# Cross attention in a decoder kernel: the second shift between the products with values and with ones, remainder sums and values' copies on ScalarE, value bias through the output weights

## Chip, cores and metric

The kernel runs on one core of a Trainium2 chip. The metric is device time in microseconds of one execution, as the median of three runs. Engines: TensorE (PE; its weight loads are listed as PEld), VectorE (DVE), ScalarE (ACT), GpSimd (POOL) and SyncE (SP).

## What is computed

Two decoder layers on 32 sequences of 128 tokens with 128 channels. Layer 0 is self attention with rotary positions, cross attention to a context of 32 x 128 x 96, and a mixture of experts; layer 1 is causal attention, latent attention over the context and a second mixture of experts. The change bears on layer 0's cross attention, with 16 heads of 8 channels, and in two details on the other attentions:

```python
x = x + _L0_xattn_ref(_layernorm(x, axis=-1), ctx_768, L0_xattn_Wq, L0_xattn_bq, ...)

def _L0_xattn_ref(query, key_value, Wq, bq, Wk, bk, Wv, bv, Wo, bo):
    NUM_HEADS = 16
    CLAMP = 10000.0
    ...
    q = (query @ Wq + bq).reshape(B, Nq, H, D).transpose(0, 2, 1, 3)
    k = (key_value @ Wk + bk).reshape(B, Nkv, H, D).transpose(0, 2, 1, 3)
    v = (key_value @ Wv + bv).reshape(B, Nkv, H, D).transpose(0, 2, 1, 3)
    attn = jnp.einsum('bhqd,bhkd->bhqk', q, k) * scale
    attn = jnp.clip(attn, -CLAMP, CLAMP)
    attn = jax.nn.softmax(attn, axis=-1)
    attn = jnp.where(jnp.any(jnp.isnan(attn)), jnp.asarray(1.0 / Nkv, attn.dtype), attn)
    x = jnp.einsum('bhqk,bhkd->bqhd', attn, v).reshape(B, Nq, Cq)
    return x @ Wo + bo
```

## The kernel before

The program is a chain of phases, each a block in which every engine runs its own list of instructions; semaphores order them between engines. Phase 0 (`attention`) does the self attention of all 32 batches and then the cross attention of all 32, as one pipeline without a break between. Phase 1 is the first mixture of experts, phase 2 the causal attention (`attention` again), phase 3 all of the rest.

Batches are taken in groups of four. Once a group: layer statistics on DVE (step `mo`, L693, L697), their inverse root on POOL (`rs`), the normalised rows on ACT (`ln`, L592), transposes of the rows (`x`, L508) and of the context (`c`, L515) on PE, each split into a rounded part on ACT (`xh`, `ch`) and a remainder on DVE (`xl` L701, `cl` L709; `cs` L705 sums the keys), the projections of keys, queries and values on PE (`k`, `q`, `v`, L391 to L393, three products each), the copies of keys and queries out of their bank on ACT (L576), rounded parts on ACT (`kh`, `qh`, L585), remainders on POOL (`kl`, `ql`, L784), sums of these remainders on DVE (`ks`, `qs`, L714; they are only looked at for values that are not finite) and the values with their bias on DVE (`v`, L679, four instructions).

Once a batch, in the cross stage: scores with queries on the partitions, for two units of heads at a time (`s0`, `s1`, L422), and the negated maximum over the keys on DVE (`m0`, `m1`, L630), for the batch two ahead; a clip of these maxima on POOL (`mc`, L811), their transposes on PE (`m`, L467) and a copy on ACT (`m`, L564), for the batch one ahead; scores with keys on the partitions (`T`, L437 to L442), a clip of each half on DVE (`x0`, `x1`, L636), the shift of each half by the maxima as a product on PE (`f0`, `f1`, L454) and an exponential of each half on ACT (`e0`, `e1`, L557); for the batch one back the products of the probabilities with the values and with ones (`w`, L488, 16 and 16), which give numerator and denominator side by side in one bank, reciprocal and product on DVE (`n`, L656, L660); and for the batch two back the output projection on PE (`y`, L501) and its addition to x on DVE (`a`, L722). The bank of the products with values and ones is also that of the transposed maxima; projections, transposes and the output projection share another.

The order in each engine's list is written out by hand in a table, a line of steps for each engine and stage. A step `name^lead` is one of a group, in the turn of the batch that lies `lead` before that group's first; other steps come in each turn. Where self and cross steps fall into the same turn, they are merged by their relative place in the two lines. These are the cross stage's lines:

```python
"PE": "T s0 k^3 m y x^4 f0 w q^3 f1 s1 c^4 v^3",
"ACT": "m xh^4 kh^3 e0 q^3 qh^3 e1 ch^4 ln^5 k^4",
"DVE": "cs^3 cl^3 x0 mo^7 a x1 m0 xl^4 n m1 qs^1 ks^2 v^3",
"POOL": "kl^1 ql^1 mc q1 q0 km bo^2 rs^5",
```

Self and causal attention weigh values and ones in one pass, from `values_sums`, where a column of ones stands behind the values of each head.

Of the kernel before, what the change touches and what calls it, by code (L numbers as in the profile page):

```python
# [20 lines left out]
P = 128  # L21
B, D, DC = 32, 128, 96
H, DH = 16, 8
GB = 4
# [89 lines left out]
def load_setup(nc, x, weights, cols, rows, consts, later, sb, sem, ready, routed):  # L114

    with ExitStack() as ctx:
# [29 lines left out]
        def _(pool):  # L146
# [14 lines left out]
            for v in sb["v_sums"]:  # L161
                for j in range(U):
                    pool.memset(v[:, :, j:H:U, HALF * (j % 2) + DH], 1.0)
# [77 lines left out]
def attention(nc, phase, kinds, sb, bank, context=None, x_ready=None):  # L241
# [8 lines left out]
    def of_group(G):  # L250
        return kinds[G // NG]
# [42 lines left out]
    AHEAD = {"T": 0, "f0": 0, "f1": 0, "y": -2, "s0": 2, "s1": 2, "m": 1, "w": -1, "e0": 0, "e1": 0, "x0": 0, "x1": 0,  # L294
             "m0": 2, "m1": 2, "n": -1, "a": -2, "mc": 1, "q0": 1, "q1": 1, "km2": 2, "km": 3}

    def steps(engine):


        for n in range(-10, NBT + 2):  # L300
            found = []
            for number, k in enumerate(kinds):
                order = ORDERS[k][engine].split()
                for place, step in enumerate(order):
                    name, _, lead = step.partition("^")
                    first = n + int(lead) if lead else n + AHEAD[name]
# [17 lines left out]
    turns, sums = count("POOL", ("kt", "qt")), count("DVE", ("ks", "qs"))  # L324

    with ExitStack() as ctx:
# [9 lines left out]
        if "cross" in kinds:  # L336
            ctx_in = buf("ctx_in", [P, GB, DC])
            c_hi, c_lo = buf("c_hi", [DC, GT], F32R), buf("c_lo", [DC, GT], F32R)
# [27 lines left out]
        heads_read, shares_done = sem("heads_read"), sem("shares_done")  # L366

# [21 lines left out]
        def _(pe):  # L389
            def split_matmul(out, l, r):  # L390
# [79 lines left out]
            def weigh(n):  # L470
# [4 lines left out]
                if one_pass(n):  # L475
                    out = HEADS.rearrange("p (t a c) -> p t a c", a=2, c=32)
                    for j in range(U):
                        for u in range(U):
                            mm = pe.matmul(out[rows_of(u), :, j // 2, :], V_SUMS[(n // GB) % 2][:, n % GB, U * u + j, :],
# [4 lines left out]
                for of, c in ((lambda u, j: V[(n // GB) % 2][:, n % GB, U * u + j, :], 0),  # L484
                              (lambda u, j: head_ones[:, j, :], P)):
                    for j in range(U):
# [44 lines left out]
            for step, i in steps("PE"):  # L531
# [10 lines left out]
                elif step == "w":  # L542
                    weigh(i)
                elif step == "x":
# [7 lines left out]
        def _(act):  # L552
# [50 lines left out]

            for step, i in steps("ACT"):
                if step in ("e0", "e1"):
                    exps(i, int(step[1]))
                elif step == "m":
# [16 lines left out]
        def _(dve):  # L624
# [47 lines left out]
            def values(G):  # L672
# [3 lines left out]
                for j in range(U):  # L676
# [1966 lines left out]
```

## Time and profile before

| | us |
|---|---|
| median of three runs | 1313.14 |
| lowest, highest | 1307.62, 1318.99 |
| profiled execution | 1306.53 |
| its span, first to last instruction | 1304.4 |
| TensorE busy in the span | 1079.9 (83%) |
| VectorE | 949.6 (73%) |
| ScalarE | 674.6 (52%) |
| GpSimd | 797.1 (61%) |

The shares are means over stages with different limits: the cross stage's first clip starts at 262.0 us and its last at 504.9. A row of a timeline gives the start in us from the span's start, the duration in us, the engine, the line, the operation, out<-in by the program's names, how many instructions are merged into the row, and in brackets how long the engine stood idle before it and who ended that.

### The profile page before, as it was taken

The numbers are of one execution on the slowest core, as the hardware profiler recorded it, in microseconds if no ns is written. First come the engines' busy times: TensorE is split into PE (matmuls) and PEld (weight loads), VectorE is DVE, ScalarE is ACT, GpSimd is POOL, SyncE is SP. The second block draws the span as 40 slices with busy tenths as digits, with TensorE's granted clock in tenths as the row PEclk, the third lists the DMA queues.
The fourth block names the chain that finished last, engine by engine and source line by source line (L and its number), as shares of the span: only waits on it lengthen the run. The fifth ranks groups of instructions, "written<-read, shape, count | busy, mean of one in ns | idle before, by whom it ended". The sixth has DMA issues, their size and how long they took to land. (4 is left out here: it accounts for less than half of the span.)

```text
span 1304.4 us, 31319 instructions
## 1 busy us (share of the span) xinstructions
PE 1079.9 (83%) x11009; PEld 807.4 (62%) x11009; DVE 949.6 (73%) x2308; ACT 674.6 (52%) x1306; POOL 797.1 (61%) x895
## 2 busy tenths in 40 slices
PE   1799998888888887699978999994699888299992
PEld 0466665555555555566644666663598887299992
DVE  3598887479999996666644777775599976566764
ACT  2345554334455543345534655654789755166661
POOL 4788885535655651444436767762878687675662
PEclk9999999569999998699996999997799999599996
DMA  9930000000000000000000000000001001367765
GB/s 345 381 130 2 2 2 7 9 15 16 16 16 16 16 10 2 1 1 1 1 1 1 2 3 3 2 3 14 19 8 30 5 26 38 117 197 233 224 213 199
DMA packets 51705, 75.79 MB, mean 58 GB/s; under 512 B 13134, under 2 KB 31699, under 8 KB 51296
## 3 DMA queue, kind: packets, MB, share of 16 engines
q1 hardware_dynamic: 43488, 61.09, 14.7%
q0 software_dynamic: 4544, 8.47, 1.8%
q10 hardware_dynamic: 3520, 4.23, 0.9%
q8 instruction: 90, 1.47, 0.4%
q14 instruction: 63, 0.52, 0.1%
HBM read 40.89 MB, written 31.70 MB: 56 GB/s over the span
## 5 line engine op out<-in xcount | busy, mean ns | idle before, releaser
L630 DVE TENSOR_REDUCE maxes<-bank 128x8 f32<-128x1024 f32 x192 | 233.6, 1217 | 46.8 <-PE bank L422 45.5
L557 ACT ACTIVATE self_probs<-bank 128x1024 f32<-128x1024 f32 x128 | 129.1, 1022 | 45.7 <-PE bank L454 45.3
L788 POOL TENSOR_TENSOR self_k_hi_m<-self_kq_hi,const 128x512 fp32r<-128x512 f32 x64 | 66.5, 1038 | 73.4 <-ACT self_kq_hi L585 73.4
L1540 POOL DMA_INDIRECT returned<-relu_y,relu_slots x78 | 81.0, 1039 | 47.3 <-DVE relu_y L1512 32.8
L564 ACT ACTIVATE self_neg_max<-bank 128x512 fp32r<-128x512 f32 x64 | 38.2, 597 | 135.6 <-PE bank L467 135.6
L1458 ACT ACTIVATE relu_hidden<-bank,cols 128x256 f32<-128x256 f32 x156 | 74.1, 475 | 44.1 <-PE bank L1427 41.0
L1435 PE MATMUL bank<-relu_w_tiles,relu_hidden 128*128 128x128 f32 x624 | 95.0, 275 | 0.0
L1435 PEld LDWEIGHTS bank<-relu_w_tiles,relu_hidden 128*128 128x128 f32 x624 | 83.4, 192 | 0.0
L636 DVE TENSOR_SCALAR bank<-bank 128x1024 f32<-128x1024 f32 x64 | 78.2, 1224 | 3.3 <-PE bank L442 3.2
L2422 POOL DMA_INDIRECT routed<-latent_rows,latent_place_i x64 | 62.6, 978 | 24.4 <-issue 22.2
L454 PE MATMUL bank<-self_neg_max,const_r 32*128 32x512 f32 x256 | 63.7, 488 | 8.8 <-DVE bank L636 5.7
L1314 POOL TENSOR_TENSOR ffn_hidden<-ffn_product,ffn_gate 128x512 f32<-128x512 f32 x32 | 40.9, 1278 | 43.4 <-ACT ffn_gate L1072 35.5
L788 POOL TENSOR_TENSOR self_q_hi_m<-self_kq_hi,const 128x512 fp32r<-128x512 f32 x64 | 66.5, 1040 | 0.2 <-PE bank L454 0.2
L788 POOL TENSOR_TENSOR self_q_lo_m<-self_kq_lo,const 128x512 fp32r<-128x512 f32 x64 | 66.5, 1039 | 0.2 <-issue 0.2
L467 PE MATMUL bank<-ident,maxes 128*128 128x128 f32 x384 | 66.1, 297 | 0.5 <-POOL maxes L811 0.3
L557 ACT ACTIVATE causal_probs<-bank 128x1024 f32<-128x1024 f32 x64 | 63.7, 1022 | 3.6 <-PE bank L454 2.2
L467 PEld LDWEIGHTS bank<-ident,maxes 128*128 128x128 f32 x384 | 43.5, 147 | 33.1 <-issue 26.7
L422 PE MATMUL bank<-self_k_hi_m,self_kq_hi 32*128 32x512 f32 x256 | 60.3, 460 | 4.0 <-DVE maxes L630 2.6
L437 PE MATMUL bank<-self_q_hi_m,self_kq_hi 32*128 32x512 f32 x256 | 33.9, 506 | 34.5 <-ACT self_probs L557 32.8
L788 POOL TENSOR_TENSOR causal_q_lo_m<-causal_kq_lo,const 128x512 fp32r<-128x512 f32 x32 | 33.5, 1047 | 44.8 <-PE bank L454 44.7
L1425 PE MATMUL bank<-relu_s_hi,relu_w_hi 128*128 128x256 f32 x156 | 57.2, 367 | 1.0 <-DVE relu_s_lo L1488 0.9
L2399 POOL TENSOR_TENSOR latent_inverse<-latent_norms_kept,latent_power 128x6 f32<-128x6 f32 x32 | 42.6, 1331 | 13.9 <-DVE latent_norms_kept L2073 13.9
(409 smaller groups left out, 3523.4 us busy)
## 6 DMA issues: line engine op xcount, KB each, us to landing
relu_w_tiles<-in_w_ffn SPq DMA_DIRECT2D x39, 512.0 KB, 3.9
routed<-blank SPq DMA_DIRECT2D x1, 19760.0 KB, 61.4
relu_slots<-routed SPq DMA_DIRECT2D x39, 130.0 KB, 3.1
x_all<-in_x SPq DMA_DIRECT2D x8, 256.0 KB, 8.3
x_before<-x_all SPq DMA_DIRECT2D x8, 256.0 KB
relu_w_tiles<-returned SPq DMA_DIRECT2D x4, 512.0 KB, 8.0
latent_mask_rows<-returned ACTq DMA_DIRECT2D x4, 512.0 KB, 8.5
self_ctx_in<-in_ctx SPq DMA_DIRECT2D x8, 192.0 KB, 2.4
```

The source lines that it names most:

```text
L422: mm = pe.matmul(s_bank(u), kq_hi[QUERY][(n // GB) % 2][rows_of(u), batch_cols(n)], k_hi_m[n % 2][rows_of(u), :, :], start=not causal, sto ...
L454: mm = pe.matmul(t_bank(u), cr[rows_of(u), C_ONES + u * P:C_ONES + (u + 1) * P], neg_max[n % 2][rows_of(u), :], start=False, stop=True, sk ...
L467: mm = pe.transpose(OM[:, j * P:(j + 1) * P], maxes[n % 2][:, j * P:(j + 1) * P], sb["ident"][:, :])
L557: act.activation(probs[n % 2][:, 2 * pair:2 * pair + 2, :, :].rearrange("p u j q -> p (u j q)"), T[:, 2 * pair * GT:(2 * pair + 2) * GT], ...
L630: dve.tensor_reduce(out.rearrange("p j u -> p u j"), S.rearrange("p (u j k) -> p u j k", u=2, j=U), AX.X, ALU.max, negate=True).then_inc(m ...
L636: dve.tensor_scalar(t, t, CLAMP / scale, -CLAMP / scale, ALU.min, ALU.max).then_inc(clipped, 1)
L788: pool.tensor_tensor(out[n % 2][:, :, :], src[(n // GB) % 2][:, batch_cols(n)].bitcast(F32).unsqueeze(1).broadcast_to([P, U, P]), slots.un ...
L1425: pe.matmul(out, w_hi[t % 2][:, of], s_hi[t % 2][:, :], start=True, stop=False)
L1435: mm = pe.matmul(YT[t % 2][b][:, 0:P], hidden[i % C1][:, b * P:(b + 1) * P], w_tile[t % NW][:, F1 + c * P:F1 + (c + 1) * P], start=c == 0, ...
L1458: act.activation(hidden[i % C1][:, :], HT[i % 2][:, 0:TT], ACT.Relu, bias=sb["cols"][:, bass.ds(r + (COL_RELU + c), 1)]).then_inc(hidden_d ...
L1540: pool.indirect_dma_start(returned[:, :], bass.IndirectOffsetOnAxis(ap=slots[t % NX][:, b, P:P + 1].bitcast(I32), axis=0), y[t % NY][:, b, ...
L2422: pool.indirect_dma_start(routed[:, :], bass.IndirectOffsetOnAxis(ap=place_i[u % 3][:, k, b:b + 1], axis=0), rows[G % 4][:, k, n % GB, :], ...
```

## The change

In the cross stage:

- PE: step `w` is split into `wv` (products with values) and `ws` (with ones). The second shift `f1` stands between them, and the projection of the queries `q` behind `ws`.
- ACT: the second exponential `e1` stands ahead of the copies `q` and `qh` of the queries. ACT gets the two sums of remainders, in the turn of a group's third batch behind `e1`, as copies with an accumulated output, and the copy of the values, a plain copy in one instruction.
- DVE: without the two sums and the values. The statistics `mo` stand behind the second clip `x1` in place of ahead of `a`. A dash in the table keeps the relative place of the steps around it.
- The bias of the values is no longer added to each value. As the weights of a softmax sum to one, it passes through the output weights as a constant row: one product on PE at the start of phase 0, added by DVE to the output bias. PE and DVE wait for one another there, and the addition of the output bias on POOL waits for it.
- The tiles of values are laid out so that the head of 8 channels stands at the start of every 32 columns, and the 32 weight columns are a window that starts 24 columns per head later (cross) or 32 less 16 for odd heads (self, causal). With this the values of self and causal attention are written by one instruction on DVE in place of four, and their columns of ones by two memsets in place of eight.

```diff
-        "PE": "T s0 k^3 m y x^4 f0 w q^3 f1 s1 c^4 v^3",
+        "PE": "T s0 k^3 m y x^4 f0 wv f1 ws q^3 s1 c^4 v^3",
...
-                for of, c in ((lambda u, j: V[(n // GB) % 2][:, n % GB, U * u + j, :], 0),
-                              (lambda u, j: head_ones[:, j, :], P)):
-                    for j in range(U):
-                        for u in range(U):
-                            mm = pe.matmul(OM[rows_of(u), c:c + P], of(u, j), probs[n % 2][:, u, j, :],
-                                           start=j == 0, stop=j == U - 1)
+                for j in range(U):
+                    for u in range(U):
+                        pe.matmul(OM[rows_of(u), 0:P], V[(n // GB) % 2][:, n % GB, u, (32 - DH) * j:(32 - DH) * j + 32], probs[n % 2][:, u, j, :],
+                                  start=j == 0, stop=j == U - 1)
+
+            def weigh_ones(n):
+                for j in range(U):
+                    for u in range(U):
+                        mm = pe.matmul(OM[rows_of(u), P:2 * P], head_ones[:, j, :], probs[n % 2][:, u, j, :],
+                                       start=j == 0, stop=j == U - 1)
                 mm.then_inc(weighted, 1)
...
+            def sum_lo(G, i):
+                act.wait_ge(lo_done, remainders[("kl", "ql")[i], G])
...
+                act.activation(summed[:, :], kq_lo[i][G % 2][:, :].bitcast(F32), ACT.Copy,
+                               accum_out=sb["lo_sums"][:, c:c + 1]).then_inc(lo_summed, 1)
+
+            def values(G):
+                act.wait_ge(projected, projections["v", G])
+                if of_group(G - 2) == "cross":
+                    act.wait_ge(weighted, GB * G - GB)
+                act.activation(V[G % 2][:, :, :, :].rearrange("p b u (j c) -> p b (u j) c", c=32)[:, :, :, 0:DH],
+                               PB.rearrange("p (b h d) -> p b h d", b=GB, h=H), ACT.Copy).then_inc(pb_read, 1)
...
+            if "cross" in kinds:
+                c = ATT["cross"] * P
+                pe.matmul(OM[:, 0:P], sb["cols"][:, COL_V0:COL_V0 + 1].broadcast_to([P, P]), sb["w_out"][:, c:c + P],
+                          start=True, stop=True).then_inc(bias_made, 1)
+                pe.wait_ge(bias_added, 1)
...
+            if "cross" in kinds:
+                dve.wait_ge(bias_made, 1)
+                c = ATT["cross"] * P
+                bias_row = sb["rows"][:, c:c + P]
+                dve.tensor_tensor(bias_row, OM[:, 0:P], bias_row, ALU.add).then_inc(bias_added, 1)
```

Where the instructions stand, first on TensorE (PE) in the turn of a group's second batch, from the first shift (`self_neg_max,const_r`) to the first product of the values' projection (`w_hi,self_c_hi`; `self_x_hi` and `self_x_lo` are the queries' projection, `self_k_hi_m` the scores). Before:

```order
L454 MATMUL bank<-self_neg_max,const_r 128x512 x2
L488 MATMUL bank<-self_probs,values 32x128 x16
L488 MATMUL bank<-self_probs,head_ones 32x128 x16
L391 MATMUL bank<-self_x_hi,w_hi 128x512
L392 MATMUL bank<-self_x_lo,w_hi 128x512
L393 MATMUL bank<-self_x_hi,w_lo 128x512
L454 MATMUL bank<-self_neg_max,const_r 128x512 x2
L422 MATMUL bank<-self_k_hi_m,self_kq_hi 128x512 x2
L391 MATMUL bank<-w_hi,self_c_hi 128x128
```

The same place after the change:

```order
L462 MATMUL bank<-self_neg_max,const_r 128x512 x2
L495 MATMUL bank<-self_probs,values 32x128 x16
L462 MATMUL bank<-self_neg_max,const_r 128x512 x2
L501 MATMUL bank<-self_probs,head_ones 32x128 x16
L399 MATMUL bank<-self_x_hi,w_hi 128x512
L400 MATMUL bank<-self_x_lo,w_hi 128x512
L401 MATMUL bank<-self_x_hi,w_lo 128x512
L430 MATMUL bank<-self_k_hi_m,self_kq_hi 128x512 x2
L399 MATMUL bank<-w_hi,self_c_hi 128x128
```

The second shift has moved ahead of the products with ones, and between the queries' projection and that of the values, which use one bank, only the scores are left.

On VectorE (DVE) in the same turn, from the first clip (`bank<-bank`) to the first clip of the next turn. Before:

```order
L636 TENSOR_SCALAR bank<-bank 128x1024
L693 BN_STATS self_stats<-x_all 128x6 x4
L697 BN_AGGR self_mean_var<-self_stats 128x2 x4
L722 TENSOR_TENSOR x_all<-bank,x_all 128x128
L636 TENSOR_SCALAR bank<-bank 128x1024
L630 TENSOR_REDUCE maxes<-bank 128x2x4
L656 RECIPROCAL self_recip<-bank 128x128
L660 TENSOR_TENSOR self_o_t<-bank,self_recip 128x128
L630 TENSOR_REDUCE maxes<-bank 128x2x4
L679 TENSOR_TENSOR values<-bank,rows 128x16x8 x4
L636 TENSOR_SCALAR bank<-bank 128x1024
```

The same place after the change:

```order
L670 TENSOR_SCALAR bank<-bank 128x1024
L747 TENSOR_TENSOR x_all<-bank,x_all 128x128
L670 TENSOR_SCALAR bank<-bank 128x1024
L724 BN_STATS self_stats<-x_all 128x6 x4
L728 BN_AGGR self_mean_var<-self_stats 128x2 x4
L664 TENSOR_REDUCE maxes<-bank 128x2x4
L690 RECIPROCAL self_recip<-bank 128x128
L694 TENSOR_TENSOR self_o_t<-bank,self_recip 128x128
L664 TENSOR_REDUCE maxes<-bank 128x2x4
L670 TENSOR_SCALAR bank<-bank 128x1024
```

The statistics have moved from behind the first clip to behind the second, and the values are gone.

The third place is on TensorE in the crossing from self to cross, in the turn of the self batch in which the first cross group is projected (`values_sums`: the products of the self batch; the rows end with the first product of the values' projection). Before:

```order
L422 MATMUL bank<-self_k_hi_m,self_kq_hi 128x512 x2
L391 MATMUL bank<-self_x_hi,w_hi 128x512
L392 MATMUL bank<-self_x_lo,w_hi 128x512
L393 MATMUL bank<-self_x_hi,w_lo 128x512
L479 MATMUL bank<-self_probs,values_sums 32x4x32 x16
L391 MATMUL bank<-w_hi,self_c_hi 128x128
```

The same place after the change:

```order
L430 MATMUL bank<-self_k_hi_m,self_kq_hi 128x512 x2
L488 MATMUL bank<-self_probs,values_sums 32x4x32 x16
L399 MATMUL bank<-self_x_hi,w_hi 128x512
L400 MATMUL bank<-self_x_lo,w_hi 128x512
L401 MATMUL bank<-self_x_hi,w_lo 128x512
L399 MATMUL bank<-w_hi,self_c_hi 128x128
```

The queries' projection has moved behind the products of the self batch.

## Rows read from the trace of the kernel before

**Rows 1.** Busy us (x count) of PE, PEld, DVE, ACT, POOL; clock; DMA; GB/s.
```profile
228.00:284.00 56.00, 47.13 (x352) 30.98 (x350) 31.72 (x64) 20.23 (x29) 20.77 (x25) 0.55 0.03 9
362.00:394.00 32.00, 26.26 (x392) 18.29 (x391) 30.31 (x48) 15.99 (x23) 19.49 (x26) 1.00 0.05 16
```

**Rows 2.** Timeline of VectorE in the cross stage: start, us, line, operation.
```profile
285.26 1.23 DVE L636 TENSOR_SCALAR bank<-bank 128x1024 f32<-128x1024 f32 x1 [0.25 <-PE bank L442]
...
369.36 1.22 DVE L636 TENSOR_SCALAR bank<-bank 128x1024 f32<-128x1024 f32 x1
370.49 0.86 DVE L693 BATCH_NORM_STATS2 self_stats<-x_all 128x6 f32<-128x128 f32 x4
...
372.03 1.22 DVE L636 TENSOR_SCALAR bank<-bank 128x1024 f32<-128x1024 f32 x1
...
377.35 0.89 DVE L679 TENSOR_TENSOR values<-bank,rows 128x128 f32<-128x128 f32 x4 [0.43 <-PE bank L393]
378.49 1.23 DVE L636 TENSOR_SCALAR bank<-bank 128x1024 f32<-128x1024 f32 x1 [0.25 <-PE bank L442]
...
380.96 1.22 DVE L630 TENSOR_REDUCE maxes<-bank 128x8 f32<-128x1024 f32 x1
382.32 0.96 DVE L656 RECIPROCAL self_recip<-bank 128x128 f32<-128x128 f32 x1
...
383.52 1.22 DVE L630 TENSOR_REDUCE maxes<-bank 128x8 f32<-128x1024 f32 x1
384.65 0.68 DVE L714 TENSOR_REDUCE lo_sums<-self_kq_lo 128x1 f32<-128x512 f32 x1
...
390.26 1.22 DVE L630 TENSOR_REDUCE maxes<-bank 128x8 f32<-128x1024 f32 x1
...
470.72 1.23 DVE L636 TENSOR_SCALAR bank<-bank 128x1024 f32<-128x1024 f32 x1 [0.25 <-PE bank L442]
```

**Rows 3.** Timeline of TensorE over the same group, slots 2 and 3.
```profile
372.13 1.08 PE L488 MATMUL bank<-self_probs,values 128*32 128x128 f32 x32
...
374.02 0.49 PE L391 MATMUL bank<-self_x_hi,w_hi 128*128 128x512 f32 x1
...
375.76 0.33 PE L391 MATMUL bank<-w_hi,self_c_hi 96*128 96x128 f32 x1
...
377.49 0.51 PE L437 MATMUL bank<-self_q_hi_m,self_kq_hi 32*128 32x512 f32 x4 [0.17 <-ACT self_probs L557]
...
379.87 0.50 PE L454 MATMUL bank<-self_neg_max,const_r 32*128 32x512 f32 x2 [0.38 <-DVE bank L636]
380.30 1.08 PE L488 MATMUL bank<-self_probs,values 128*32 128x128 f32 x32
381.20 1.06 PE L488 MATMUL bank<-self_probs,head_ones 128*32 128x128 f32 x32
382.18 0.50 PE L454 MATMUL bank<-self_neg_max,const_r 32*128 32x512 f32 x2
382.52 0.39 PE L422 MATMUL bank<-self_k_hi_m,self_kq_hi 32*128 32x512 f32 x2
383.89 0.51 PE L437 MATMUL bank<-self_q_hi_m,self_kq_hi 32*128 32x512 f32 x4 [0.98 <-ACT self_probs L557]
```

**Rows 4.** Timeline of ScalarE in slot 2: the queries out of their bank.
```profile
375.02 0.69 ACT L576 ACTIVATE self_full<-bank,cols 128x512 f32<-128x512 f32 x1 [1.75 <-PE bank L393]
```

**Rows 5.** Timeline of all engines near the stage's end, without sums of remainders.
```profile
489.24 1.22 DVE L630 TENSOR_REDUCE maxes<-bank 128x8 f32<-128x1024 f32 x1
...
492.57 1.08 PE L488 MATMUL bank<-self_probs,values 128*32 128x128 f32 x32
...
495.79 1.22 DVE L630 TENSOR_REDUCE maxes<-bank 128x8 f32<-128x1024 f32 x1
```

**Rows 6.** Timeline of TensorE in the crossing from self to cross.
```profile
223.07 1.08 PE L479 MATMUL bank<-self_probs,values_sums 128*32 128x128 f32 x32 [0.94 <-ACT self_neg_max L564]
...
236.23 1.69 PE L479 MATMUL bank<-self_probs,values_sums 128*32 128x128 f32 x32
```

More of the change, by code:

```diff
@@ L323, in attention @@
     rounded, remainders = count("ACT", ("kh", "qh")), count("POOL", ("kl", "ql"))
-    turns, sums = count("POOL", ("kt", "qt")), count("DVE", ("ks", "qs"))
+    turns, sums = count("POOL", ("kt", "qt")), count("ACT", ("ks", "qs"))
     with ExitStack() as ctx:
@@ L606, in _ @@
                     exps(i, int(step[1]))
+                elif step == "v":
+                    values(i)
+                elif step in ("ks", "qs"):
+                    sum_lo(i, "kq".index(step[0]))
                 elif step == "m":
@@ L675, in values @@
                     dve.wait_ge(weighted, GB * G - GB)
-                for j in range(U):
-                    at = lambda x: x.rearrange("p (u j d) -> p u j d", u=U, j=U)[:, :, j, :]
-                    tile, c = (V_SUMS, HALF * (j % 2)) if of_group(G) in ONE_PASS else (V, DH * j)
-                    op = dve.tensor_tensor(tile[G % 2][:, :, j:H:U, c:c + DH],
-                                           PB.rearrange("p (b u j d) -> p b u j d", b=GB, u=U, j=U)[:, :, :, j, :],
-                                           at(rows(G, R_VALUES)).unsqueeze(1).broadcast_to([P, GB, U, DH]), ALU.add)
-                op.then_inc(pb_read, 1)
+                dve.tensor_tensor(V_SUMS[G % 2][:, :, :, :].rearrange("p b u (j c) -> p b (u j) c", c=32)[:, :, :, 0:DH],
+                                  PB.rearrange("p (b h d) -> p b h d", b=GB, h=H),
+                                  rows(G, R_VALUES).rearrange("p (h d) -> p h d", h=H).unsqueeze(1)
+                                  .broadcast_to([P, GB, H, DH]), ALU.add).then_inc(pb_read, 1)
             def moments(G):
@@ L765, in add_bias @@
                 pool.wait_ge(xn_done, G + 1)
+                if of_group(G) == "cross":
+                    pool.wait_ge(bias_added, 1)
                 x = x_group(G)
@@ L1141, in _ @@
             act.wait_ge(mean_made, 1)
-            act.activation(v_mean[:, :], H1[0][:, 0:B], ACT.Identity, scale=1.0 / P, bias=sb["cols"][:, COL_V0:COL_V0 + 1])\
-                .then_inc(mean_copied, 1)
+            act.activation(v_mean[:, :], H1[0][:, 0:B], ACT.Copy, scale=1.0 / P).then_inc(mean_copied, 1)
             act.wait_ge(ready["ffn0"], 16)
@@ L2498, in decoder @@
                 "raw_ffn0": buf("raw_ffn0", [P, W_FFN0]),
-                "v": [buf(f"values{i}", [P, GB, H, 32]) for i in range(2)],
-                "v_sums": [buf(f"values_sums{i}", [P, GB, H, 32]) for i in range(2)],
+                "v": [buf(f"values{i}", [P, GB, U, P]) for i in range(2)],
+                "v_sums": [buf(f"values_sums{i}", [P, GB, U, P]) for i in range(2)],
                 "head_ones": buf("head_ones", [P, U, 32]),
```

27 lines of the change are left out of this document (14 added, 13 removed), and 4 rows, old and new, of the table ORDERS.

## Prediction

> **What bounds the kernel now.** I read first how busy each engine is in a stretch of the cross stage, then the vector engine's timeline over one group of four batches, then TensorE's over the same time, and last the place where the cross stage runs out of preparation. In the 32 us from 362 VectorE is busy for 30.31 us, TensorE for 26.26, ScalarE for 15.99 and GpSimd for 19.49, at a granted clock of 1.00 [rows 1]. So VectorE looks like the bound, and work taken from it should pay. The timelines say something narrower.
>
> I call the four batches of a group slots 1 to 4. A slot runs from one first clip to the next. In slot 3 the first clip starts at 378.49, the first shift at 379.87 (1.38 later), the products with the values at 380.30 (0.43 later), those with the ones at 381.20 (0.90), the second shift at 382.18 (0.98) and the scores at 382.52 (0.34) [rows 3]. The reciprocal starts at 382.32, 0.14 after the products' end at 382.18 [rows 2, 3]. The maximum before it began at 380.96; with the pitch of 1.13 that lies between a pair of wide VectorE instructions it would have let the reciprocal go at 382.09. So even here VectorE waits 0.23 for TensorE: the slot is a circle through both engines. It goes on from the reciprocal to the second maximum at 383.52, through GpSimd's clip of the maxima, the transposes and ScalarE's copy of them to the next products with the values, since these share a bank with the transposed maxima. From second maximum to second maximum it takes 390.26 - 383.52 = 6.74 with a remainder sum on VectorE in between (the sum at 384.65, 0.68 long) [rows 2]. Where the stage has no more sums, the same circle is closed from 489.24 to 495.79, in 6.55: the second maximum is followed by the products at 492.57 [rows 5]. A sum of 0.6 therefore costs 0.19 of the slot's time, because the other arc of the circle is right behind it.
>
> In slot 2 the projections decide. The queries' product starts at 374.02, ScalarE takes it out of the bank from 375.02 for 0.69, the values' product uses the same bank from 375.76, and the next key scores start at 377.49, held by the last exponential for 0.17 [rows 3, 4]; the next first clip is 1.00 behind them, at 378.49 [rows 2]. The eviction of the queries is hidden, as the second shift and the scores stand between.
>
> **The change part by part.** Times below are against the profiled execution of 1306.53 us (span 1304.4 and 2.1 around it), which is 6.6 under the median of 1313.14.
>
> *Second shift between the two products.* In a slot whose reciprocal waits for the products, the second shift now stands inside what it waits for. Its price by rows: from products to shift 0.98 where ones followed values in 0.90, and shift to products 0.43; 0.98 + 0.43 - 0.90 = 0.51 later for the reciprocal [rows 3]. What it gives: the second exponential and the next key scores come earlier. In slot 3 the key scores follow the second shift by 383.89 - 382.18 = 1.71, and the first clip follows them by 1.00. With the shift at 1.38 + 0.43 + 0.98 = 2.79 after the first clip, the next clip could go at 2.79 + 1.71 + 1.00 = 5.50. The circle through the reciprocal needs over 6.5, so this gain has nobody who waits for it.
>
> A rule of the Trainium skill bears on the price. TensorEngine Tiling (Array Packing), section "Tiling Modes", says that changing the tiling mode drains TensorE; the shift uses 32 rows by 128 columns, the products 128 by 32, so a slot has four such changes where it had two. The trace agrees: shift to scores, which keeps the shape, takes 0.34, shift to products 0.43. Without the drains the price would be 0.34 a slot and the forecast some 3 us lower; the sum goes by the rows' 0.51.
>
> *Remainder sums to ScalarE.* VectorE loses two of 0.68 in slots 3 and 4. By [rows 5] that is worth 6.74 - 6.55 = 0.19 in the two intervals behind them (bounds 0 and the sum's whole pitch of 0.6). On ScalarE they stand after both exponentials of slot 3, on an engine that is half idle [rows 1]: two of about 0.7 (nearest row: its eviction of as many elements, 0.69 [rows 4]). I cost them at nothing; if the cover fails, the next copy of the maxima waits behind them, at most 1.4 a group.
>
> *Values' copies to ScalarE, bias through the output weights.* The copy of 0.89 on VectorE at 377.35 lies in a wait for TensorE: the first clip behind it still waited 0.25 [rows 2]. Nothing is gained there. On ScalarE it is one instruction of about 0.7, read before the next use of the bank, so nothing is lost either (0 to 0.7 a group). In the self and causal stages four small adds become one: 0.89 against about 0.68 for 512 elements, at most 0.21 x 16 = 3.3; VectorE mostly has room there, I take 0.5 as gain. At the very start VectorE now waits for a product of TensorE before its first statistics: bounds 0.3 and 1.5, taken 1.0, as an eviction begins 1.00 after its product's start [rows 3, 4].
>
> *Statistics behind the second clip.* At 370.49 they filled a wait for the output projection [rows 2]; now the wait stays empty, and the maxima, the reciprocal and the second maximum of slot 2 come 1.3 later. That is hidden, as the values' product is later still.
>
> *Queries' product behind the ones.* In slot 2 the second clip starts at 372.03, so the second shift can go 1.38 later, at 373.41; the products with the values, started at 372.13, are done by 373.11. Products with ones 373.84, queries 374.82, eviction 1.00 behind at 375.82, values' product 0.74 behind at 376.56. That product lasts 377.49 - 375.76 - 0.17 = 1.56, so the key scores go at 378.12 in place of 377.49: slot 2 grows by 0.63. ScalarE's new order (second exponential ahead of the queries' eviction) takes the hold by the exponential away, and the eviction of the queries is late next.
>
> **The sum.** Per group: slot 2 +0.63; then from the first clip of slot 3 to its second maximum +0.51 (383.52 - 378.49 becomes 5.54); the intervals behind slots 3 and 4 each +0.51 - 0.19 = +0.32. Together +1.78. From 285.26 to 470.72, the same first clip six groups apart [rows 2], that makes 6 x 1.78 = 10.7. The last group has no projections; four intervals at +0.51, +0.32, +0.32, +0.51, and some 0.4 back where the last batches have no maxima and the earlier exponential counts: +1.3. In the crossing from self to cross the products of the last self batches (1.69 long) move ahead of the queries' product: +1.6; less up to 0.9, as ScalarE now copies the maxima there ahead of rounding the inputs, and TensorE had waited 0.94 for that copy [rows 6]; and +0.6 in the first slot 2: +1.3. Start +1.0, self and causal -0.5. 10.7 + 1.3 + 1.3 + 1.0 - 0.5 = +13.8. That is 1320.3 by the profiled execution and 1327 by the median: 1.05% slower. A measurement of this kernel can tell about 1% from no change.
>
> **The rivals.** (1) *VectorE is the bound and is relieved.* For it: 30.31 of 32 us busy. Then a group loses two sums of 0.6, and the earlier second shift (0.98 x 1 in slot 2, where the key scores waited for the exponential) counts too: about 2.2 a group over 7 groups, 15 us, 1298. Against it: the reciprocal's wait of 0.23 and the 6.55 without sums. It decides from the point where the products with ones end before VectorE is through with its maximum. 15%.
> (2) *The pieces cancel.* Slot 2 does not grow, since the eviction of the queries hides behind the scores, which are held by the later maximum anyway; the circle pays 0.34: about +0.64 a group, +4.5, and +2 at the edges: 1320. 17%, within 1%.
> (3) *The crossing keeps its clock.* From 228 to 284 the granted clock is 0.55, near the level of 1.2 GHz [rows 1], after TensorE had waited for others [rows 6]. If the new order closes such a wait, the 47 us of busy time shrink by up to half, of which I let 12 count: 1315. 5%, within 1%.
> (4) *The clock falls in the cross stage.* The slots get longer and TensorE's share falls from 26.26 of 32 to some 25; if a stretch of two groups runs at 1.2 GHz as the crossing does, some 15 us come on top: 1342. 8%. Against it: 1.00 over the whole stretch [rows 1].
>
> **How the numbers follow.** The forecast has 55%; its own range is 1319 to 1336, from the bounds of the sums (6 to 7 groups x 0.41 x 2), the drains (3) and the start and crossing (2 each). Half of it lies over 1% slower. With rival 4 that gives slower 0.40, and same 0.28 + 0.17 + 0.05 less rounding, 0.45; faster 0.15. The range leaves out rival 1 in its greater part and the end of rival 4: 1302 to 1341.
>
> **What would show it.** In the trace after: first clip to reciprocal in slot 3 from 3.83 to about 4.34; VectorE waiting for the products with ones before each reciprocal, half a microsecond or more; from second maximum to second maximum in slots 3 to 4 about 7.06; the key scores ready over a microsecond before the first clip uses them; the queries' product in slot 2 about 5.5 after the first clip, where it is 4.66. The forecast is wrong if the reciprocal doesn't wait, if slot 2 is under 9.1 long, or if a group takes under 30.8.

## The result, and the profile after

The changed kernel takes 1366.6 us (median of five runs, 1365.22 to 1384.24), the kernel before 1313.14: ratio 1.0425, 95% interval 1.0371 to 1.0479. It is slower, as forecast, but by four times as much: 1327 was predicted, with a range to 1341.

The profiled execution is the 1384.24 (span 1382.2), 77.7 over that of before; it is the longest of the five, the other four lie between 1365.22 and 1367.40. Where the 77.7 lie: the start +1.1; the pace of the first self groups +6.0 (it doesn't come from the change of the start: the run with the split alone, below, has the start of the kernel before and shows it too, and the run with four products has the changed start and does not); the crossing from the last normalisation of the self stage to the first clip +4.9 (84.9 to 89.8); the cross stage from the first of its first clips to the last of them +62.9 (241.6 to 304.5); all behind it +2.9. So the cross stage is the question.

The same windows as in [rows 1] and one more, over one group of the changed kernel; columns as there:

```profile
228.00:284.00 56.00, 43.87 (x341) 29.23 (x337) 26.38 (x52) 19.48 (x28) 19.92 (x24) 0.63 0.04 12
362.00:394.00 32.00, 28.35 (x289) 19.42 (x287) 19.54 (x29) 13.79 (x23) 14.44 (x19) 0.66 0.03 9
404.00:446.00 42.00, 36.04 (x391) 23.91 (x392) 28.39 (x41) 17.66 (x27) 19.33 (x25) 0.76 0.04 12
```

The granted clock is the share of its full speed at which TensorE was let run; it has two levels, 1.00 (2.4 GHz) and 0.50 (1.2 GHz), and a figure between them is a mean over a stretch. In the stretch that had 1.00 [rows 1] it is now 0.66. TensorE is busy for longer (28.35 for 26.26) with fewer products (289 for 392), and VectorE has gone from 30.31 busy of 32 us to 19.54: it waits now, for a TensorE that is slow. On the pages of the profile, the rows of granted clocks (tenths, 40 slices of the span; the kernel before first) and two groups of the changed kernel say the same:

```profile
PEclk9999999569999998699996999997799999599996
PEclk9999998568777777878999699999699999589996
...
L430 PE MATMUL bank<-self_k_hi_m,self_kq_hi 32*128 32x512 f32 x256 | 65.9, 505 | 30.5 <-DVE maxes L664 29.7
...
L690 DVE RECIPROCAL self_recip<-bank 128x128 f32<-128x128 f32 x32 | 30.6, 957 | 58.1 <-PE bank L501 58.1
```

The ninth to the seventeenth digit of the changed kernel, 687777778, are its cross stage; before, the stage was the ninth to the sixteenth, 69999999. TensorE's idle time ahead of the scores is 30.5 us, 29.7 of it ended by a maximum, and the reciprocals wait 58.1 us for the products with ones. The first of these groups on the page of the kernel before, where it had 4.0 us of idle time:

```profile
L422 PE MATMUL bank<-self_k_hi_m,self_kq_hi 32*128 32x512 f32 x256 | 60.3, 460 | 4.0 <-DVE maxes L630 2.6
```

Now the signs that the prediction named. VectorE of the changed kernel at full clock, from the second maximum of slot 2 to the first clip of slot 4:

```profile
334.03 1.22 DVE L664 TENSOR_REDUCE maxes<-bank 128x8 f32<-128x1024 f32 x1
336.25 1.23 DVE L670 TENSOR_SCALAR bank<-bank 128x1024 f32<-128x1024 f32 x1 [1.00 <-PE bank L450]
...
340.66 0.96 DVE L690 RECIPROCAL self_recip<-bank 128x128 f32<-128x128 f32 x1 [0.73 <-PE bank L501]
341.65 0.29 DVE L694 TENSOR_TENSOR self_o_t<-bank,self_recip 128x128 f32<-128x128 f32 x1
341.86 1.21 DVE L664 TENSOR_REDUCE maxes<-bank 128x8 f32<-128x1024 f32 x1
342.99 1.22 DVE L670 TENSOR_SCALAR bank<-bank 128x1024 f32<-128x1024 f32 x1
```

First clip to reciprocal is 340.66 - 336.25 = 4.41 (predicted 4.34, before 3.83 [rows 2]), with a wait of 0.73 for the products with ones. What TensorE does in the same slot, and in the same slot two groups later:

```profile
339.08 0.50 PE L462 MATMUL bank<-self_neg_max,const_r 32*128 32x512 f32 x2
339.51 1.08 PE L501 MATMUL bank<-self_probs,head_ones 128*32 128x128 f32 x32
340.52 0.50 PE L430 MATMUL bank<-self_k_hi_m,self_kq_hi 32*128 32x512 f32 x2
340.79 0.51 PE L445 MATMUL bank<-self_q_hi_m,self_kq_hi 32*128 32x512 f32 x4
...
343.22 0.50 PE L430 MATMUL bank<-self_k_hi_m,self_kq_hi 32*128 32x512 f32 x2 [1.45 <-DVE maxes L664]
...
419.62 1.08 PE L501 MATMUL bank<-self_probs,head_ones 128*32 128x128 f32 x32
...
423.33 0.67 PE L430 MATMUL bank<-self_k_hi_m,self_kq_hi 32*128 32x512 f32 x2 [1.46 <-DVE maxes L664]
...
426.12 1.94 PE L495 MATMUL bank<-self_probs,values 128*32 128x128 f32 x32
```

The key scores (L445) no longer wait: they start at 340.79 and, as forecast, are done over 1 us before the clip at 342.99 uses them. TensorE then stands still in one piece, 1.45 us, until the second maximum lets the scores (L430) go. Before, it waited 0.98 ahead of the key scores [rows 3]; the wait of 0.38 ahead of the first shift [rows 3] is there in both kernels (0.37 in this slot). In all TensorE now idles 1.60 us in this slot (6.74 long, 5.14 busy), for 1.37 before. Behind the second of these waits, 1.46 at 423.33, the products with values take 1.94 in place of 1.08. TensorE's clock in windows of 2 us over the second of these places:

```profile
420.00:422.00 2.00, 1.87 (x42) 1.17 (x30) 1.25 (x4) 1.91 (x5) 2.00 (x3) 1.00 0.35 131
422.00:424.00 2.00, 0.67 (x3) 0.29 (x4) 2.00 (x3) 0.18 (x2) 1.17 (x3) 0.87 0.00 0
424.00:426.00 2.00, 2.00 (x8) 1.46 (x8) 0.81 (x3) 0.60 (x1) 2.00 (x3) 0.50 0.00 0
426.00:428.00 2.00, 2.00 (x36) 1.40 (x34) 2.00 (x2) 1.02 (x1) 1.75 (x4) 0.50 0.03 8
```

From 1.00 to 0.50 right behind the idle piece. It comes back at about 430 and is lost again behind the next such wait (1.52 at 433.19). The third fall of the group, at 447 in slot 2, comes behind three shorter waits close together:

```profile
443.91 0.49 PE L430 MATMUL bank<-self_k_hi_m,self_kq_hi 32*128 32x512 f32 x2 [0.74 <-DVE maxes L664]
445.01 0.50 PE L399 MATMUL bank<-self_c_hi,w_hi 96*128 96x512 f32 x1 [0.60 <-DVE self_c_lo L740]
...
446.85 0.46 PE L514 MATMUL bank<-w_out,self_o_t 128*128 128x128 f32 x2 [0.43 <-ACT self_full L591]
```

The last two of these waits are as long in the kernel before, where the clock holds; in place of the first it has one of 0.41 ahead of the key scores. The first clips of this group start at 416.37, 423.10, 432.96 and 444.88, the next group's at 457.22: 40.85 us a group where it was 30.73, and the prediction's 32.5.

### The profile page after: what moved, and what is told of

It is laid out like the page before. It is cut to its first block and busy times, and to the rows that moved or that the text cites. A ratio compares the mean times of both kernels' runs of the same rounds, so it can differ in the third digit from the quotient of the medians.

```text
span 1382.2 us, 31284 instructions
## 1 busy us (share of the span) xinstructions
PE 1150.8 (83%) x11011; PEld 847.9 (61%) x11011; DVE 932.5 (67%) x2213; ACT 692.1 (50%) x1346; POOL 797.4 (58%) x889
## 5 line engine op out<-in xcount | busy, mean ns | idle before, releaser
L430 PE MATMUL bank<-self_k_hi_m,self_kq_hi 32*128 32x512 f32 x256 | 65.9, 505 | 30.5 <-DVE maxes L664 29.7
L462 PE MATMUL bank<-self_neg_max,const_r 32*128 32x512 f32 x256 | 74.2, 572 | 4.6 <-DVE bank L670 4.5
L475 PE MATMUL bank<-ident,maxes 128*128 128x128 f32 x384 | 71.1, 314 | 1.9 <-POOL maxes L841 1.8
L690 DVE RECIPROCAL self_recip<-bank 128x128 f32<-128x128 f32 x32 | 30.6, 957 | 58.1 <-PE bank L501 58.1
L841 POOL TENSOR_SCALAR maxes<-maxes 128x16 f32<-128x16 f32 x32 | 7.0, 218 | 107.6 <-DVE maxes L664 107.6
L475 PEld LDWEIGHTS bank<-ident,maxes 128*128 128x128 f32 x384 | 46.5, 155 | 35.9 <-issue 27.2
L1343 POOL TENSOR_TENSOR ffn_hidden<-ffn_product,ffn_gate 128x512 f32<-128x512 f32 x32 | 41.0, 1281 | 44.0 <-ACT ffn_gate L1102 34.1
L430 PEld LDWEIGHTS bank<-self_k_hi_m,self_kq_hi 32*128 32x128 f32 x256 | 27.5, 204 | 60.9 <-issue 49.4
L747 DVE TENSOR_TENSOR x_all<-bank,x_all 128x128 f32<-128x128 f32 x96 | 27.4, 285 | 55.0 <-PE bank L514 53.9
```

Of the source, the lines that this page charges most:

```text
L430: mm = pe.matmul(s_bank(u), kq_hi[QUERY][(n // GB) % 2][rows_of(u), batch_cols(n)], k_hi_m[n % 2][rows_of(u), :, :], start=not causal, sto ...
L462: mm = pe.matmul(t_bank(u), cr[rows_of(u), C_ONES + u * P:C_ONES + (u + 1) * P], neg_max[n % 2][rows_of(u), :], start=False, stop=True, sk ...
L475: mm = pe.transpose(OM[:, j * P:(j + 1) * P], maxes[n % 2][:, j * P:(j + 1) * P], sb["ident"][:, :])
L1343: pool.tensor_tensor(hidden_of(n, k)[:, :], product[j % 2][:, :], gate[j % 2][:, :], ALU.mult)\
```

## The experiments

The theory (A): the sum of the prediction holds at full clock, but the moved shift gathers TensorE's idle time into a wait ahead of the scores, and the clock falls behind it, up to three times a group. The rivals: the other moves make the slots long and the low clock is a symptom (B), both add (C), or the idle share of a slot counts, wherever it lies (D). "Group" in this table is the mean of six groups, from first clip to first clip of slot 3, in the profiled execution; "clock" is the granted clock from 362 to 394. Each ratio is to the kernel before as it ran beside that kernel (medians from 1312.46 to 1315.81).

| kernel | median us | ratio to before (95%) | group us | clock |
|---|---|---|---|---|
| before | 1313.14 | | 30.9 | 1.00 |
| changed | 1366.60 | 1.0425 (1.0371 to 1.0479) | 39.9 | 0.66 |
| changed, ones and queries' product ahead of the shift | 1337.13 | 1.0142 (1.0072 to 1.0211) | 34.4 | 0.93 |
| before, split and order of TensorE as changed | 1372.87 | 1.0411 (1.0340 to 1.0482) | 39.6 | 0.66 |
| changed, four products that nobody reads | 1337.00 | 1.0176 (1.0103 to 1.0248) | 34.1 | 1.00 |
| the same with two | 1343.22 | 1.0229 (1.0165 to 1.0292) | 34.7 | 0.92 |
| changed, statistics back | 1372.43 | 1.0430 (1.0340 to 1.0520) | 38.8 | 0.66 |
| the same, and ones ahead of the shift | 1319.71 | 1.0044 (1.0004 to 1.0084) | 31.5 | 0.89 |
| the same, and 0.6 us more in the circle | 1340.09 | 1.0237 (1.0204 to 1.0270) | 35.0 | 0.93 |
| sums, values and bias only | 1318.32 | 1.0014 (0.9978 to 1.0050) | 33.5 | 0.84 |
| changed, second maximum ahead of the reciprocal | 1371.08 | 1.0441 (1.0373 to 1.0508) | 39.8 | 0.66 |
| before, crossing filled | 1306.14 | 0.9969 (0.9942 to 0.9996) | 30.7 | 1.00 |

**The pair that decides.** Two kernels that differ by one exchange on TensorE. The first is the changed kernel with the statistics in their old place:

```diff
-        "DVE": "cs^3 cl^3 x0 - a x1 mo^7 m0 xl^4 n m1 - -",
+        "DVE": "cs^3 cl^3 x0 mo^7 a x1 m0 xl^4 n m1 - -",
```

> The changed kernel with the statistics back ahead of the output's addition, as before; all else as changed. Theory A: only one slot in four is touched, and the waits before the scores in the others stay, so the clock falls as before: 1350 to 1368. Rival B (the statistics behind the second clip delay the maxima and with them everything): a group falls by 1.3 us and more, the time to 1320 to 1340.

Measured: 1372.43, a little above A's range. The statistics' place does nothing for the time, and B falls for them. TensorE of this kernel behind the key scores of slot 3, then a window of some 40 us around it:

```profile
417.92 0.62 PE L430 MATMUL bank<-self_k_hi_m,self_kq_hi 32*128 32x512 f32 x2 [1.46 <-DVE maxes L664]
...
404.00:446.00 42.00, 36.14 (x408) 24.02 (x410) 27.28 (x39) 18.56 (x28) 18.22 (x23) 0.74 0.04 12
```

The second kernel adds the exchange:

```diff
-        "PE": "T s0 k^3 m y x^4 f0 wv f1 ws q^3 s1 c^4 v^3",
+        "PE": "T s0 k^3 m y x^4 f0 wv ws f1 q^3 s1 c^4 v^3",
```

> The run with the statistics back (1372 us), with one exchange on TensorE: products with ones ahead of the second shift, the queries' product still behind both. Theory A: the wait before the scores is split again, clock 1.00, a group 30.4 to 31.2 us, time 1308 to 1322, some 55 us under its twin. Rival B (the queries' product and its eviction behind the shift and the exponential make the stage long): stays above 1335.

Measured: 1319.71, 52.7 us less for the place of 16 small products. TensorE of this kernel, slots 4 and 1:

```profile
402.82 1.08 PE L501 MATMUL bank<-self_probs,head_ones 128*32 128x128 f32 x32
403.84 0.50 PE L462 MATMUL bank<-self_neg_max,const_r 32*128 32x512 f32 x2
404.18 0.39 PE L430 MATMUL bank<-self_k_hi_m,self_kq_hi 32*128 32x512 f32 x2
405.55 0.50 PE L445 MATMUL bank<-self_q_hi_m,self_kq_hi 32*128 32x512 f32 x4 [0.98 <-ACT self_probs L572]
...
406.53 0.50 PE L430 MATMUL bank<-self_k_hi_m,self_kq_hi 32*128 32x512 f32 x2
```

The key scores wait 0.98 for the exponential again, as in [rows 3], and the scores behind them for nothing that the profile names. From 404 to 446 the granted clock is 1.00 (0.74 in its twin), and a group at full clock is 6.40 + 6.56 + 8.30 + 9.35 = 30.6 us, 0.1 under the kernel before. In three groups the clock still falls once, in slot 2, so the mean group is 31.5, a little over A's 31.2.

**Each half alone.** The split and TensorE's order brought into the kernel before, nothing else:

```diff
-        "PE": "T s0 k^3 m y x^4 f0 w q^3 f1 s1 c^4 v^3",
+        "PE": "T s0 k^3 m y x^4 f0 wv f1 ws q^3 s1 c^4 v^3",
```

> The kernel before with one edit: the products split, the second shift between them and the queries' product behind them; sums, values and statistics stay where they were. Theory A: TensorE's wait before the scores is some 1.6 us (1.45 and the 0.19 that the sums put on the circle), the clock falls to half up to three times a group, time 1355 to 1375. Rival B: the groups grow by 1 to 2 us at full clock, as in the prediction's sum, time 1315 to 1330. Rival C: about 1340.

Measured: 1372.87, the whole loss, with the sums still on VectorE. And the rest of the change without TensorE's order:

```diff
-        "PE": "T s0 k^3 m y x^4 f0 wv f1 ws q^3 s1 c^4 v^3",
-        "ACT": "v^2 m xh^4 kh^3 e0 e1 q^3 qh^3 ks^-2 qs^-2 ch^4 ln^5 k^4",
-        "DVE": "cs^3 cl^3 x0 - a x1 mo^7 m0 xl^4 n m1 - -",
+        "PE": "T s0 k^3 m y x^4 f0 wv ws q^3 f1 s1 c^4 v^3",
+        "ACT": "v^2 m xh^4 kh^3 e0 q^3 qh^3 e1 ks^-2 qs^-2 ch^4 ln^5 k^4",
+        "DVE": "cs^3 cl^3 x0 mo^7 a x1 m0 xl^4 n m1 - -",
```

> The changed kernel with the orders of TensorE, of ScalarE's exponentials and of VectorE's statistics as before: what is left of the change is the sums of remainders and the values' copies on ScalarE, the bias through the output weights and the layouts. Theory A (the moved second shift alone brings the waits and the low clock): granted clock 1.00 in the cross stage, a group 30.3 to 30.8 us, time 1308 to 1318. Rival B (the sums and copies on ScalarE cost the time, being in the way of its exponentials): a group over 32 us, time above 1330.

Measured: 1318.32, ratio 1.0014: no change, at the upper end of A's time. Its ten executions go from 1306 to 1331, and the profiled one is the longest (span 1329.3), so the group and the clock in the table, which miss A's, are not those of its median. In it slot 2 takes 12.2 to 12.3 us, with the clock down, in five groups and 9.14 in one. What tips slot 2 in one group and not in another is not known.

A first try at the same was less clean, since ScalarE kept the second exponential ahead of the queries' eviction while TensorE had their products the other way round:

```diff
-        "PE": "T s0 k^3 m y x^4 f0 wv f1 ws q^3 s1 c^4 v^3",
+        "PE": "T s0 k^3 m y x^4 f0 wv ws q^3 f1 s1 c^4 v^3",
```

> The changed kernel with TensorE's line back in its old order (products with values, with ones, queries' product, second shift); sums, values' copies, statistics, bias and layouts stay as changed. Theory A (the shift between the products gathers TensorE's idle time into one wait of some 1.45 us before the scores, and the clock falls behind it): the wait is split again, granted clock 1.00 in the cross stage, a group 30 to 31 us, time within 1% of before, 1303 to 1322. Rival B (the longer groups come from the other moves: statistics behind the second clip, sums and values on ScalarE): the group stays above 36 us and the time above 1350. Rival C (both parts add): about 1335.

Measured: 1337.13, which is rival C's number. Slot 2 is 10.25 at its shortest (9.14 before) and mostly 11.6 where the clock falls in it; in it TensorE waits 0.91 for the queries' eviction ahead of the values' product, which waited for nothing there before. So here a second part does add to the time, but one of this kernel's own making: two orders that only work together had been taken apart.

**Filling the wait.** If the clock is the cause, more work on TensorE in its wait must make the changed kernel faster:

```diff
+            def keep_busy(n):
+                heads_free(n - 1)
+                for _ in range(4):
+                    pe.matmul(OM, sb["w_hi"][:, 0:P], cr[:, 0:GT], start=True, stop=True)
...
                 if step == "T":
                     key_scores(i)
+                    if B0 + 2 <= i:
+                        keep_busy(i)
```

> The changed kernel, and behind each batch's key scores in the cross stage four products of 128x512 that nobody reads, from constants into the bank of the maxima, once that is free. They add some 0.9 us of work for TensorE in its wait of 1.45 us. Theory A: granted clock 1.00 in the cross stage, a group 32.5 to 33.5 us, time 1318 to 1330, although TensorE does more. Rival B: the clock is a symptom of slots that are long for another reason; the group stays at 40 us or grows, time 1365 or more.

Measured: 1337.00. TensorE of this kernel in one slot, then the window of [rows 1]:

```profile
364.43 0.44 PE L450 MATMUL bank<-self_q_hi_m,self_kq_lo 32*128 32x512 f32 x4
365.10 1.20 PE L547 MATMUL bank<-const_r,w_hi 128*128 128x512 f32 x4 [0.24 <-DVE self_o_t L701]
366.33 0.50 PE L430 MATMUL bank<-self_k_hi_m,self_kq_hi 32*128 32x512 f32 x2
...
362.00:394.00 32.00, 29.71 (x378) 19.30 (x368) 25.77 (x37) 16.05 (x26) 16.44 (x22) 1.00 0.05 16
```

The clock is 1.00, and 30 us are back although TensorE does 1.2 us more in every slot. The time is over the 1330 that I had expected at most and the group of 34.1 over 33.5, because four products are too many: slot 4 keeps its 7.12, but slot 3 becomes 7.91, and a group at full clock 33.8. In one group the clock still falls, at 426. With two:

> As the run with four products that nobody reads behind the key scores, but with two: about 0.5 us of work in the wait of 1.45 us, and no later scores. Theory A: with the clock at 1.00 a group is the prediction's sum, 32.5 to 32.8 us, and the time 1320 to 1330. If half the wait is still too much, the clock falls in part of the slots: a group of 34 to 38 us, time 1335 to 1355. Rival B: no gain, 1365.

Measured: 1343.22, as forecast for half the wait being still too much. Two groups in the middle run at full clock throughout, with slots of 7.45, 7.13, 9.12 and 9.62 (33.3 us); in each of the other four one slot is long by 0.6 to 3 us, with the clock down. Fewer products leave shorter groups at full clock and a clock that falls more often.

**One wait, or the idle share?** The first attempt splits the wait by exchanging two steps on VectorE:

```diff
-        "DVE": "cs^3 cl^3 x0 - a x1 mo^7 m0 xl^4 n m1 - -",
+        "DVE": "cs^3 cl^3 x0 - a x1 mo^7 m0 xl^4 m1 n - -",
```

> The changed kernel with one exchange on VectorE: the second maximum stands ahead of the reciprocal and the division, not behind them. At full clock a slot keeps about its 7.1 us, and TensorE's idle time in it about its 1.5 us, but the scores no longer wait for the reciprocal: the idle time is split into some 0.4 us before the scores and some 0.8 before the transposes. Theory A (one gathered wait is what the clock falls behind): granted clock 1.00, a group 32 to 34 us, time 1318 to 1335. Rival D (TensorE's idle share of a slot decides, however it is split): the clock falls as in the changed kernel, a group 38 us or more, time 1350 to 1370.

Measured: 1371.08, on D's side. TensorE of this kernel behind the key scores of slot 3:

```profile
454.34 0.50 PE L430 MATMUL bank<-self_k_hi_m,self_kq_hi 32*128 32x512 f32 x2 [0.67 <-DVE maxes L664]
455.53 0.63 PE L475 MATMUL bank<-ident,maxes 128*128 128x128 f32 x4 [0.69 <-DVE self_o_t L694]
455.99 0.39 PE L514 MATMUL bank<-w_out,self_o_t 128*128 128x128 f32 x2
456.67 0.61 PE L462 MATMUL bank<-self_neg_max,const_r 32*128 32x512 f32 x2 [0.29 <-DVE bank L670]
```

The wait is split into 0.67 and 0.69, with 0.5 us of work between, and the clock falls all the same, at 457 (in another group it held through two such slots). So one unbroken wait isn't needed, and A in that strict form is wrong. But the pieces lie close together, and the time of this kernel is no clean vote for D: at the start of slot 2 the exchange made one long wait ahead of the keys' product, 1.79 us where the changed kernel has 0.60, and behind it the clock falls in five groups:

```profile
436.27 0.68 PE L399 MATMUL bank<-self_c_hi,w_hi 96*128 96x512 f32 x1 [1.79 <-DVE self_c_lo L740]
```

The other attempt keeps TensorE's order of the good kernel (1319.71) and makes the slot as long as the changed kernel's by work on VectorE:

```diff
                 dve.tensor_tensor(o_t[n % 2][:, :], OM[:, 0:P], recip[n % 2][:, :], ALU.mult).then_inc(heads_done, 1)
+                dve.tensor_reduce(unread[:, n % 2:n % 2 + 1], sb["const"][:, 0:GT], AX.X, ALU.add)
```

> The kernel of the run with the second shift behind the ones (1319.7 us), and on VectorE in the cross stage a sum of 128x512 constants that nobody reads, between the division and the second maximum: some 0.6 us more in the circle, without touching TensorE's order. The slot gets about as long as in the changed kernel (7.1 us), and TensorE idles as long, but part of it before the key scores and part before the scores. Theory D (TensorE's idle share of a slot decides): the clock falls as in the changed kernel, time 1350 to 1375. Theory A (the place of the second shift, which gathers the idle time, decides): clock mostly 1.00, a group 32 to 33 us, time 1325 to 1340.

Measured: 1340.09, at A's upper end and under D's range; the group of 35.0 is longer than A's 32 to 33. TensorE of this kernel, slots 4 and 1 of one group, then two windows over the first of them:

```profile
337.50 0.40 PE L431 MATMUL bank<-self_k_hi_m,self_kq_hi 32*128 32x512 f32 x2
338.88 0.50 PE L446 MATMUL bank<-self_q_hi_m,self_kq_hi 32*128 32x512 f32 x4 [0.98 <-ACT self_probs L573]
...
340.45 0.50 PE L431 MATMUL bank<-self_k_hi_m,self_kq_hi 32*128 32x512 f32 x2 [0.61 <-DVE maxes L665]
...
337.00:339.00 2.00, 1.02 (x19) 0.45 (x12) 1.88 (x4) 1.29 (x2) 1.39 (x3) 1.00 0.00 0
339.00:341.00 2.00, 1.39 (x15) 0.73 (x16) 2.00 (x3) 1.27 (x4) 0.50 (x2) 1.00 0.00 0
```

Its slots at full clock are 6.75, 7.15 and 9.14, the same as the changed kernel's 6.74, 7.12 and 9.12, and TensorE idles no less in them: 1.72, 1.83 and 2.19 us (length less busy time) for 1.60, 1.70 and 1.89 in the changed kernel. Here the largest waits are two, 0.98 and 0.61, with 1.0 us of key scores between, and of these three slots in seven groups only two are long (8.45 and 8.37). In slot 2 the clock still falls (11 to 12 us), so the longer circle isn't free. But D falls: with no less idle time in a slot the changed kernel's clock falls in three places a group and this one's mostly in one. In these slots, as far as these runs tell, it counts how closely together the idle time lies. The two kernels also differ in how often TensorE changes between shift and products; but the run with four products keeps the changed order at a clock of 1.00, so the order by itself doesn't bring the clock down.

Idle time isn't the whole account, either. In slot 2 the clock can fall with almost none of it, behind the values' projection, twelve small products some 0.11 us apart. In the kernel of 1319.71 us it fell at 484.6:

```profile
482.00:484.00 2.00, 1.64 (x12) 1.05 (x10) 1.63 (x3) 1.72 (x3) 0.11 (x1) 1.00 0.00 0
484.00:486.00 2.00, 2.00 (x19) 1.72 (x19) 0.04 (x1) 0.60 (x1) 2.00 (x3) 0.66 0.00 0
```

In its profiled execution the kernel before has the same twelve products in each group and holds its clock behind them. What decides in slot 2 was not found.

**A use of it.** In the crossing TensorE waits too, and its clock is low in the kernel before [rows 1]. The same filling there, in the kernel before:

```diff
+                if step == "k" and i == G0:
+                    keep_busy(turn, 8)
                 if step == "T":
+                    turn = i
+                    if B0 - 5 <= i < B0 + 3 and B0 < NBT:
+                        keep_busy(i, 4)
                     key_scores(i)
```

> The kernel before with TensorE's waits filled only in the crossing from self to cross: four products that nobody reads ahead of the key scores of eight batches, eight ahead of the first keys' projection. If filling holds the clock there too, the stretch from 228 to 284 us (granted clock 0.55, TensorE busy 47 of 56 us) shortens to some 40 to 46 us and the time falls by 8 to 15 us, to 1299 to 1306. If the waits there are too long or too many to fill, or the clock falls in spite of it, the products cost up to 8 us at half clock: 1314 to 1322.

Measured: 1306.14, ratio 0.9969 (0.9942 to 0.9996): 0.3% under the kernel before, with an interval that only just leaves out no change. The window of this kernel:

```profile
228.00:284.00 56.00, 46.49 (x432) 30.96 (x434) 35.04 (x73) 22.11 (x33) 24.82 (x30) 0.88 0.04 13
```

The granted clock is 0.88 for 0.55, yet only some 4 to 6 us come of it (4 by the ratio, 6 by the medians, 1306.14 for 1312.46 beside it), where I had expected 8 to 15. In the profiled execution it is 103.3 us from the last normalisation of the self stage to the third first clip of the cross stage, for 108.2 before. What holds the crossing now wasn't tried.

## Why the prediction was wrong, point by point

*Second shift between the two products.* The price was right: 4.41 from first clip to reciprocal for 4.34 forecast, and 314.07 - 306.95 = 7.12 from second maximum to second maximum, for 7.06, where the clock is full; the queries' product in slot 2 starts 5.40 after the first clip, for 5.5. What failed is the other half of that step: the gain for the key scores "has nobody who waits for it". Nobody loses by that, it seemed. But TensorE, through early, must then stand still until the second maximum, 1.45 us in one piece; its clock falls behind that, and the sum had no term for it. Its size: in the profiled execution the stage grew by 62.9 where 12.0 (10.7 and 1.3) was forecast, so some 50 us; by the medians the kernel came out 39.6 over the forecast of 1327. The prediction's three signs of being wrong say nothing of this: the reciprocal waits, slot 2 is over 9.1 and a group over 30.8, all as forecast. They asked whether the change costs less than thought, and none looked at the clock.

*Rival 4, the clock falls in the cross stage.* This was the right mechanism, held at 8%, and mis-sized: "a stretch of two groups", 15 us. It was every group: once in the first, twice in the second, three times in each of the others. The argument against it, a clock of 1.00 over the whole stretch [rows 1], says only that the old order keeps it. And TensorE's share of 25 of 32 that I worked out as the danger was no measure: in slots 3, 4 and 1 at full clock TensorE is busy 17.30 of 23.04 us in the run with the longer circle and 17.80 of 22.98 in the changed kernel, whose clock falls more often. The place of the idle time was to be read off the new order: the wait of 0.98 ahead of the key scores goes, and one of 1.45 ahead of the scores comes.

The Trainium skill tells of such a case, in TensorE: Matmul & The Clock Gate, section "A second HAM failure mode: psum-queue depth-cycling": a kernel that goes through its PSUM banks in turn (PSUM is the memory that TensorE writes to), in which TensorE is idle for short times between groups of products, so that its clock swings between both levels. The trace agrees on the swing, 1.00 and 0.50 by turns behind waits of 1.5 us; here it came with the order of the products, not with a use of other banks.

*The rest of the sum.* At full clock the slots of the changed kernel are 9.63 (slot 2), 6.74, 7.12 and 9.12: 32.61 a group, for 30.73 + 1.78 = 32.51 forecast. Slot 2 grew by 0.49 (forecast 0.63). The run with four products, at full clock in the cross stage but for one fall, gives 1337 with 1.2 us a group too much from the fillers themselves (7.91 for 6.74), about 8 us over seven groups; without them that would be 1329, an estimate near the forecast of 1327. So the sum holds, under a condition that the change itself broke. (The chance of slower was put too high by its own terms: half of 55% and the 8% of rival 4 are 0.36, and 0.40 was put down.)

*Sums and values to ScalarE.* Hidden, as costed: 0.62 and 0.60 each, and the run that has only these stands at 1.0014. *Statistics.* Hidden: 1372 with them in their old place, 1367 in the new. *Bias at the start.* The first transposes of TensorE start at 26.71 for 25.48: +1.23, for 1.0. *The crossing.* +4.9 for 1.3; its clock is low in both kernels, and in the changed one it first falls earlier (0.59 from 218 to 222, where it was 1.00 before). That this makes every term weigh more is argued, not shown.

*Rivals 1 to 3.* VectorE was not the bound: it lost its sums and waited 58.1 us ahead of the reciprocals. The pieces did not cancel: a group at full clock grew by 1.88, not 0.64. The crossing did not keep its clock: 0.63 from 228 to 284, for 0.55 before.

## What to carry to other kernels

When an order is changed so that an engine gets done earlier, look for what it then does: if TensorE's short waits are gathered closely together, its clock can fall, and that may cost many times what the order gives or takes. List TensorE's waits of a period in the old order and in the new, by size and place, and give a low clock a chance of its own where they come together. As a test, put products that nobody reads into the wait: if the granted clock rises and the kernel gets faster, it was the clock.

## Not expected of the hardware

That TensorE's clock falls behind 1.45 us of waiting in slots in which it idles 1.6 to 1.7 us in all, and mostly stays at 1.00 with no less idle time in pieces of 0.98 and 0.61 with 1.0 us of work between; that extra products of 1.2 us in each slot made a kernel 30 us faster. On ScalarE the read-out of an accumulated sum is an instruction of its own of 0.19 us behind the copy of 0.62. What tips slot 2 to half clock in one group, or one execution, of the same kernel and not in another (1306 to 1331 us for the kernel with sums and values only) stays open.
